# The second attention's class rows computed inside the last image's body instead of behind it

### What does this kernel compute?

```python
def _L1_attn_ref(src, ...):
    ...
    dense_output = ctx @ out_proj_w.T + out_proj_b
    Q = src @ Qp_w.T + Qp_b
    K = src @ Kp_w.T + Kp_b
    V = src @ Vp_w.T + Vp_b
    QK = jnp.einsum('bqr,bkr->bqk', Q, K) / math.sqrt(R)
    aw = jax.nn.softmax(QK, axis=-1)
    kk = max(1, int(s * 0.2))
    topv, topi = jax.lax.top_k(aw, kk)
    sparse_attn = jnp.zeros_like(aw).at[bi, si, topi].set(topv)
    sparse_attn = sparse_attn / (jnp.sum(sparse_attn, axis=-1, keepdims=True) + 1e-09)
    sparse_output = jnp.einsum('bqk,bkd->bqd', sparse_attn, V)
    sig = jax.nn.sigmoid(lam)
    fused = sig * dense_output + (1.0 - sig) * sparse_output
    x = _layernorm(src + fused, ln1_g, ln1_b)
    ...
```

### What was edited?

The class rows' work is wrapped into functions and called in the last image's body (where `more` is false). SyncE issues the load of the scores and that of all the values between `max_rows` and `sums_out` of the last image. VectorE takes the rows' maxima in slot 8 and does the rounds behind slot 17, before `shares`; ScalarE's exponential stands between the heads 10 and 11; TensorE's products run in slot 16 and sum up in bank SB + 2 instead of ST. The last `project` waits for the scaled contexts only behind its sparse part, and 14 of the 17 statistics are aggregated ahead of the last image's sum.

```diff
--- before.py
+++ after.py
@@ -1530,6 +1530,15 @@
                 sp.dma_start(rsb[:, :, :].rearrange("p c n -> p (c n)"),
                              d["fa_rs"].unsqueeze(1).broadcast_to([4, STRIP, QUADS * TOKP])).then_inc(z["rsb_in"], 16)
 
+            def all_class_scores():
+                sp.wait_ge(z["s2row_out"], 16 * BATCH)
+                sp.dma_start(s2c[:, :], d["fa_s2c"]).then_inc(z["s2c_in"], 16)
+
+            def all_values():
+                sp.wait_ge(z["v2_out"], 16 * BATCH)
+                sp.wait_ge(z["st_ps"], N * (BATCH - 1))
+                sp.dma_start(v2all, d["fa_v2"].rearrange("b p c n -> p b c n")).then_inc(z["v2_in"], 16)
+
             def body(u, p, more):
                 if more:
                     strips_out(u + 1, 1 - p, 0, 0, "qh_ready", "q_out", "q_in")
@@ -1544,6 +1553,9 @@
                     class_scores(u + 1)
                     sparse_class_values(u + 1, 1 - p)
                     values_out(u + 1, 1 - p)
+                else:
+                    all_class_scores()
+                    all_values()
                 sums_out(u, p)
                 sums_in(u)
                 if more:
@@ -1569,11 +1581,6 @@
             values_out(0, 0)
             for u in range(BATCH):
                 body(u, u % 2, u + 1 < BATCH)
-            sp.wait_ge(z["s2row_out"], 16 * BATCH)
-            sp.dma_start(s2c[:, :], d["fa_s2c"]).then_inc(z["s2c_in"], 16)
-            sp.wait_ge(z["v2_out"], 16 * BATCH)
-            sp.wait_ge(z["st_ps"], N * (BATCH - 1))
-            sp.dma_start(v2all, d["fa_v2"].rearrange("b p c n -> p b c n")).then_inc(z["v2_in"], 16)
             sp.wait_ge(z["fetched"], 16 * len(loads))
 
         @block.gpsimd
@@ -1791,6 +1798,11 @@
                     last = cp(E2[:, t, 0:TOK], ps[:, SB + 2 + t, 0:TOK], ACT.Exp, bias=nm2[:, t:t + 1],
                               accum_out=sums2[:, t:t + 1])
                 last.then_inc(z["e2_ready"], 1)
+
+            def class_row_probs():
+                act.wait_ge(z["m2c_ready"], 1)
+                cp(E2c[:, 0:TOK], s2c[:, :], ACT.Exp, bias=nm2c[:, 0:1], accum_out=sums2c[:, 0:1]
+                   ).then_inc(z["e2c_ready"], 1)
 
             def turned_weights(u):
                 act.wait_ge(z["wt_ps"], u + 1)
@@ -1827,6 +1839,8 @@
                 probs(u, 10)
                 if more:
                     values(u + 1, 1 - p, 0)
+                else:
+                    class_row_probs()
                 probs(u, 11)
                 if more:
                     values(u + 1, 1 - p, 1)
@@ -1870,8 +1884,6 @@
             turned_maxima(0, 0)
             turned_rows(1)
             staged(act, body)
-            act.wait_ge(z["m2c_ready"], 1)
-            cp(E2c[:, 0:TOK], s2c[:, :], ACT.Exp, bias=nm2c[:, 0:1], accum_out=sums2c[:, 0:1]).then_inc(z["e2c_ready"], 1)
 
         @block.vector
         def _(dve):
@@ -2001,6 +2013,28 @@
                 for t in range(2):
                     nc.vector.bn_stats(mem["bn"][:, ds(2 * u + t, 1), :], zt[:, ds(2 * u + t, 1), :]
                                        ).then_inc(z["vfin"], 1)
+
+            def class_row_max():
+                dve.wait_ge(z["s2c_in"], 16)
+                s(nc.vector.tensor_reduce(nm2c[:, :], s2c[:, :], AX.X, ALU.max, negate=True))
+                s.wait()
+                dve.sem_inc(z["m2c_ready"], 1)
+
+            def class_row_weights():
+                dve.wait_ge(z["e2c_ready"], 1)
+                B8 = slice(0, BATCH)
+                for r in range(ROUNDS):
+                    keep_round(s, r, E2c[:, :], WKc[:, :], top[B8, :], rep[B8, :])
+                kept_weights(s, E2c[:, 0:TOK], WKc[:, 0:TOK], sums2c[:, 0:1], kept[B8, 0:1], r2c[:, 0:1], sg[B8, 1:2])
+                s(ts(WKc[:, 0:TOK], WKc[:, 0:TOK], r2c[:, 0:1], None, ALU.mult))
+                s.wait()
+                dve.sem_inc(z["wkc_ready"], 1)
+                s(ts(d8[:, :], ident[B8, B8], WKc[:, 0:1], None, ALU.mult))
+                dve.wait_ge(z["wct_ps"], 1)
+                for c in range(2):
+                    s(tt(wcm[:, c], bc(ps[:, SB, c * BATCH:(c + 1) * BATCH], 1, BATCH), mem["eye8"][:, :, :], ALU.mult))
+                s.wait()
+                dve.sem_inc(z["wcm_ready"], 1)
 
             def body(u, p, first, more, two):
                 st.unit(u)
@@ -2014,6 +2048,8 @@
                         statistics(u - 1)
                     if sl == 8 and more:
                         class_max(u + 1)
+                    elif sl == 8:
+                        class_row_max()
                     if sl in (8, 9) and more:
                         values(u + 1, 1 - p, sl - 8)
                     if more:
@@ -2028,6 +2064,8 @@
                         keep(u, t, r)
                         if r == ROUNDS - 1:
                             keep_weights(u, t)
+                if not more:
+                    class_row_weights()
                 shares(u)
                 st.end()
 
@@ -2051,33 +2089,17 @@
                     sparse_max(0)
             staged(dve, body)
 
-            dve.wait_ge(z["s2c_in"], 16)
-            s(nc.vector.tensor_reduce(nm2c[:, :], s2c[:, :], AX.X, ALU.max, negate=True))
-            s.wait()
-            dve.sem_inc(z["m2c_ready"], 1)
-            dve.wait_ge(z["e2c_ready"], 1)
-            B8 = slice(0, BATCH)
-            for r in range(ROUNDS):
-                keep_round(s, r, E2c[:, :], WKc[:, :], top[B8, :], rep[B8, :])
-            kept_weights(s, E2c[:, 0:TOK], WKc[:, 0:TOK], sums2c[:, 0:1], kept[B8, 0:1], r2c[:, 0:1], sg[B8, 1:2])
-            s(ts(WKc[:, 0:TOK], WKc[:, 0:TOK], r2c[:, 0:1], None, ALU.mult))
-            s.wait()
-            dve.sem_inc(z["wkc_ready"], 1)
-            s(ts(d8[:, :], ident[B8, B8], WKc[:, 0:1], None, ALU.mult))
-            dve.wait_ge(z["wct_ps"], 1)
-            for c in range(2):
-                s(tt(wcm[:, c], bc(ps[:, SB, c * BATCH:(c + 1) * BATCH], 1, BATCH), mem["eye8"][:, :, :], ALU.mult))
-            s.wait()
-            dve.sem_inc(z["wcm_ready"], 1)
+            dve.wait_ge(z["vfin"], 2 * BATCH - 2)
+            aggregate(nc, mem, range(2 * BATCH - 2))
             add_attention(BATCH - 1)
             statistics(BATCH - 1)
             dve.wait_ge(z["yc_ps"], 1)
-            s(tt(zt[B8, CLS, :], zt[B8, CLS, :], ps[B8, ST, 0:SEQ], ALU.add))
+            s(tt(zt[0:BATCH, CLS, :], zt[0:BATCH, CLS, :], ps[0:BATCH, SB + 2, 0:SEQ], ALU.add))
             s.wait()
             s(nc.vector.bn_stats(mem["bn"][:, CLS, :], zt[:, CLS, :]))
             s.wait()
             dve.wait_ge(z["vfin"], 2 * BATCH)
-            aggregate(nc, mem)
+            aggregate(nc, mem, range(2 * BATCH - 2, TILES))
 
         @block.tensor
         def _(pe):
@@ -2256,10 +2278,10 @@
 
             def project(u, p, done=False):
 
-                pe.wait_ge(z["cn_ready"], u + 1)
                 if done:
                     pe.wait_ge(z["wc_taken"], u + 1)
                 else:
+                    pe.wait_ge(z["cn_ready"], u + 1)
                     pe.wait_ge(z["e0_ready"], 2 * u + 4)
                 pe.wait_ge(z["v2_taken"], 2 * u + 2)
                 pe.wait_ge(z["v2c_in"], 16 * (u + 1))
@@ -2268,9 +2290,24 @@
                     for k in range(2):
                         mm(dst, wT[:, k, cols], v2[:, p, k, :], start=(k == 0), stop=False)
                     mm(dst, wTc[:, cols], v2c[:, p, :], start=False, stop=False)
+                    if done and t == 0:
+                        pe.wait_ge(z["cn_ready"], u + 1)
                     for c in range(QUADS):
                         last = mm(dst, cx[:, p, c, cols], w["o"][:, c, :], start=False, stop=(c == QUADS - 1))
                 last.then_inc(z["proj_ps"], 1)
+
+            def class_rows():
+                pe.wait_ge(z["wkc_ready"], 1)
+                for c in range(2):
+                    last = nc.tensor.transpose(ps[:, SB, c * BATCH:(c + 1) * BATCH], WKc[:, 1 + c * P:1 + (c + 1) * P],
+                                               ident[0:BATCH, 0:BATCH])
+                last.then_inc(z["wct_ps"], 1)
+                pe.wait_ge(z["wcm_ready"], 1)
+                pe.wait_ge(z["v2_in"], 16)
+                for b in range(BATCH):
+                    for c in range(2):
+                        mm(ps[0:BATCH, SB + 2, 0:SEQ], wcm[:, c, b, :], v2all[:, b, c, :], start=(b + c == 0), stop=False)
+                mm(ps[0:BATCH, SB + 2, 0:SEQ], d8[:, :], vc8[:, SEQ:2 * SEQ], start=False, stop=False)
 
             def body(u, p, first, more, two):
                 for sl in range(SLOTS):
@@ -2302,6 +2339,8 @@
                         turn_class_weights(u)
                     if sl == 16 and more:
                         turn_maxima(u + 1, 0, True)
+                    elif sl == 16:
+                        class_rows()
                     if more:
                         for j in HEADS_AT.get(sl, ()):
                             head_scores(u + 1, 1 - p, j)
@@ -2340,22 +2379,10 @@
```

(14 more changed lines are left out.)

### What does the profiler show before the change?

The page is one execution under the profiler, slowest core; times in us unless marked ns, Lnnn a source line. Parts: engine busy times, 40 slices in busy tenths (PEclk is TensorE's granted clock), DMA queues, the critical chain, the costliest instruction groups (busy, mean ns, idle before and its releaser), DMA issues. The chain is left out here.

```text
span 1476.2 us, 21690 instructions
## 1 busy us (share of the span) xinstructions
PE 1118.4 (76%) x6799; PEld 807.9 (55%) x6799; DVE 765.7 (52%) x1788; ACT 384.5 (26%) x951; POOL 452.8 (31%) x527
## 2 busy tenths in 40 slices
PE   0358886750999990359999999999734999779888
PEld 0257774650677660235665665665422899646555
DVE  8955663230122224445556556656512377578885
ACT  0333331000222220114333334333210444222221
POOL 5941010117000007511202202211000577456665
PEclk9989998555899995667779769878657899989999
DMA  6016000102121113144314315414031200000000
GB/s 217 2 41 216 0 0 1 54 15 100 55 64 58 60 48 99 36 77 95 85 34 105 84 32 105 96 37 90 18 74 37 101 0 0 1 1 14 14 7 22
DMA packets 53403, 81.06 MB, mean 55 GB/s; under 512 B 8544, under 2 KB 45736, under 8 KB 52176
## 3 DMA queue, kind: packets, MB, share of 16 engines
q1 hardware_dynamic: 50128, 71.71, 19.1%
q0 software_dynamic: 3200, 8.43, 1.8%
HBM read 52.23 MB, written 27.62 MB: 54 GB/s over the span
## 5 line engine op out<-in xcount | busy, mean ns | idle before, releaser
L1933 DVE TENSOR_REDUCE fa_nm<-fa_ps 128x2 f32<-128x514 f32 x128 | 82.9, 690 | 74.4 <-PE fa_ps L2154 73.6
L1292 PE MATMUL ex_ps<-we_raw,ex_xT 128*128 x320 | 118.3, 494 | 0.0
L1773 ACT ACTIVATE fa_eT<-fa_ps 128x512 f32<-128x512 f32 x128 | 73.6, 590 | 81.7 <-PE fa_ps L2207 80.3
L1086 POOL DMA_INDIRECT ex_got<-y_rows,ex_pos_i x34 | 32.1, 943 | 196.9 <-DMA y_rows<-ex_y 186.8
L2945 PE MATMUL qf_ps<-qf_wg,qf_xT 128*128 128x352 f32 x272 | 89.9, 480 | 2.1 <-ACT qf_xT L2786 1.4
L2154 PE MATMUL fa_ps<-fa_ks,fa_qs 64*128 64x258 f32 x256 | 71.4, 408 | 15.4 <-DMA fa_ks<-fa_qk_rows 10.8
L447 PE MATMUL tk_ps<-tk_u,tk_qb 64*32 64x64 f32 x1024 | 22.8, 266 | 71.4 <-POOLq L314 59.7
L2207 PE MATMUL fa_ps<-fa_qs,fa_ks 66*128 66x256 f32 x256 | 71.3, 373 | 6.9 <-ACT fa_eT L1773 6.9
L1219 DVE COPY ex_hT<-ex_ps 128x384 f32<-128x384 f32 x40 | 22.3, 558 | 100.1 <-PE ex_ps L1301 100.1
L2154 PEld LDWEIGHTS fa_ps<-fa_ks,fa_qs 64*128 64x128 f32 x256 | 50.7, 258 | 40.6 <-issue 23.4
L2945 PEld LDWEIGHTS qf_ps<-qf_wg,qf_xT 128*128 128x128 f32 x272 | 50.6, 194 | 37.3 <-issue 6.6
(11 more groups left out here) (435 smaller groups left out, 2509.3 us busy)
## 6 DMA issues: line engine op xcount, KB each, us to landing
we_raw<-in_L_ffn_W SPq DMA_DIRECT2D x24, 384.0 KB
fa_qs<-fa_qk_rows SPq DMA_DIRECT2D x16, 514.0 KB
fa_ks<-fa_qk_rows SPq DMA_DIRECT2D x32, 257.0 KB, 9.9
x_rows<-tk_zero SPq DMA_DIRECT2D x1, 5120.0 KB, 19.1
ex_xin<-x_rows SPq DMA_DIRECT2D x40, 128.0 KB
y_rows<-ex_y SPq DMA_DIRECT2D x40, 128.0 KB, 1.7
fa_rsb<-fa_rs_rows SPq DMA_DIRECT2D x8, 528.0 KB
fa_qk_rows<-fa_qhl SPq DMA_DIRECT2D x32, 128.5 KB
```

The lines of the kernel that those rows point to most:

```text
L1086: g.indirect_dma_start(out=got[0:n, a, t, :], out_offset=None, in_=y_rows[:, :], in_offset=bass.IndirectOffsetOnAxis(ap=pos_i[0:n, a, t:t ...
L1292: last = mm(ps[:, bank + t % 2, 0:HD], xT[:, t % 2, k, :], raw[:, ds(e, 1), m, k * HD:(k + 1) * HD], start=(k == 0), stop=(k == KC - 1))
L1773: cp(eT[:, j % 8, :], ps[:, ST + j % 2, :], ACT.Exp).then_inc(z["e_ready"], 1)
L1933: nc.vector.tensor_reduce(nm[:, :, j], ps[:, b:b + 2, 0:TOK], AX.X, ALU.max, negate=True).then_inc(z["max_done"], 1)
```

### What were the times without the change?

| | us |
|---|---|
| time before, median of 3 | 1482.91 (1480.83 to 1487.86) |
| the profiled execution's own time | 1477.99 |
| span of its profile | 1476.2 |
| TensorE busy | 1118.4 (76%) |
| VectorE busy | 765.7 (52%) |
| GpSimd busy | 452.8 (31%) |
| ScalarE busy | 384.5 (26%) |

### Did it help?

New time over old: 0.9882, so faster.

The changed kernel takes 1465.19 us (median of 4 runs, 1462.22 to 1468.05) where the kernel before, run beside it, takes 1485.38 (1480.83 to 1489.14). The ratio is 0.9882, with a 95% interval of 0.9848 to 0.9917: 1.2% faster. By the ratio the gain is 17.5 us (12 to 23), by the medians 20.2.

What follows compares the result with a forecast made beforehand. Class rows' chain bounds the stage's end; moved off, the multiply ends at 1106.6, then projection 5.4 or 8.3, class product 1.9, VectorE's tail 1.1: stage ends 1115 to 1118, 17 to 20 us earlier. Forecast 1465 us, range 1459 to 1473.

Steps and rivals of the forecast that it cites:

- The class rows' chain ends last, about 19 us after the shares: End of the attention stage, kernel before: of two chains joining on TensorE, the class rows end about 19 us after the shares.
- VectorE's rounds fit into the body: Last image's body: the rounds fit between VectorE's last kept weight (1073.9) and the end of TensorE's class contexts (1084.7).
- Image 6's shares pay for the 2 MB load of the values: Image 6's fa_rsb load, in front of a projection TensorE waits for: meeting the 2 MB load costs 2.5 us.
- get back the same 2.5 us: Last image's fa_rsb load, at the stage's end: without the 2 MB load there, 2.5 us come back.
- ScalarE's exponential of the class rows: Last image's body, between two of the sixteen heads: it waits for VectorE, costing about 2 us.
- The rest of the projection, behind the shares: Stage's end, after GpSimd's multiply ends at 1106.6: takes 5.4 us, or 8.3 at a slower clock.
- The end of the stage at 1115 to 1118 us: End of the attention stage: comes at 1115 to 1118 instead of 1135.1, 17 to 20 us earlier.
- The forecast of 1465 us itself: Whole kernel: 1465 us, range 1459 to 1473; faster by over 0.5% at chance 0.93.
- The way to slower: Image 6's fa_rsb waits for the whole 2 MB (16 us), last image at half clock (20 us); slower: chance 0.02.
- The 1492 us: Whole kernel's time forecast if the strongest way to slower more than eats the gain; slower had chance 0.02.

### Why was the prediction right?

All stretches here are counted in the last image's part of the attention stage. The body runs from the issue of image 6's row sums to that of image 7's, the last image's; the tail runs from there to VectorE's last aggregate, where the stage ends. The shares are fa_rsb, which GpSimd multiplies into the contexts.

**The main cause.** The kernel went from 1485.38 to 1465.19 us (ratio 0.9882 with an interval of 0.9848 to 0.9917, that is 20.2 us by the medians, 17.5 by the ratio and 12 to 23 by its interval) because the sparse branch of the eight class rows no longer stands at the end of the attention stage. Before, after the last image's sums were issued, two chains ran: the shares (four DMAs through DRAM and GpSimd's multiply, ready after 20.2 us) and the class rows (loads, seven rounds on VectorE, 8.6 us of products), which let the projection start only after 39.6 us. Now the class rows run in the last image's body and under the shares' DMAs, and TensorE waits 5.21 us for the shares. The tail went from 50.65 to 27.96 us. With the class rows' sparse branch left out of the kernel before altogether, it took 1465.68 us, the same as the changed kernel within the scatter: the change hides all of that work but what it costs in the body.

**The class rows' chain ends last, about 19 us after the shares.** This step of the prediction held. It was read from one idle time, TensorE's 29.4 us before the transposes, and from GpSimd's end at 1104.65, and the tail shrank by 22.7 us.

**VectorE's rounds fit into the body, between its last kept weight of image 7 and the end of TensorE's class contexts.** Held, with little room: VectorE had the weights at 1095.8 us, and TensorE came to the transposes at 1096.92. In a kernel whose body was 3.5 us shorter, with the values' load and ScalarE's exponential moved later, TensorE waited 0.86 us for the weights.

**Which half of the change did it.** The prediction did not say, and the runs did. With only the two loads issued early the kernel took 1474.23 us where the kernel before took 1480.92 (ratio 0.9956); with the work in the body and only the values' load put back behind the last shares it took 1476.98 (0.9965). In the traces body and tail together lost 10.2 and 6.6 us, against 19.5 with both; by the ratios it is 6.5 and 5.2 of 17.5.

**Image 6's shares pay for the 2 MB load of the values that now follows them: 2.5 us forecast, 2.0 measured** (9.81 to 11.78 us from issue to GpSimd's start). With the values' load held back until they had arrived, it was 9.59.

**The last image's shares, which the 2 MB no longer follows, get back the same 2.5 us:** 3.15 measured (12.28 to 9.13).

**ScalarE's exponential of the class rows, put between two of the sixteen heads, waits for VectorE: 2 us forecast.** The part of the body that holds it grew by 1.5 us at the same granted clock (0.60 and 0.59), and TensorE waits 1.44 us there for the next head. Moved behind the third group of heads, it left that part 1.9 us shorter, though at a higher clock; the size is open by about a microsecond.

**The length of the body is less sure than these waits.** It was 49.80 us before and 52.98 after, and 46.59 in the kernel with the class rows' sparse branch left out, which runs the body's code of before. So single traces of one body differ by as much as the forecast and measured costs of it.

**The rest of the projection, behind the shares: 5.4 us forecast, or 8.3 at a slower clock.** It took 7.5. TensorE had waited 5.2 us, and its first eight matmul records behind the wait lasted 3.78 us where the next eight of the same kind lasted 1.99, as at the lower and the higher of its levels (1.2 and 2.4 GHz); the granted clock over the 7.5 us was 0.70 of full speed. The figure of 5.4, taken from a projection that followed straight on the products, left this out; 8.3 covered it.

**The end of the stage at 1115 to 1118 us on the clock of the trace of before.** In the trace it is 1124.71, but image 6's sums were issued 9.16 us later there than in the trace of before; counted from them, it is 1115.55. The prediction could rest on the rows of one profile only because everything that it added up lay behind that point.

**The forecast of 1465 us itself.** That the median fell 0.2 us from it is luck: the four executions of the changed kernel spread over 6 us, and the two medians of the kernel before are 1485.38 and 1480.92. What was foreseen is the gain of 17 to 20 us, against 17.5 by the ratio.

**The way to slower** (image 6's shares waiting for the whole 2 MB, 16 us, and TensorE, idle meanwhile, running the last image at half its clock, 20 us more) did not come: the shares took 2.0 us longer, not 16, since they had been issued first, and the granted clock of the body was 0.63 against 0.60 before. The 1492 us that the prediction gave for it does not follow from its terms: 36 us of cost less 17 to 20 of gain, on 1482.9, is about 1500.

### What carries over to other kernels?

Behind the last pass of a pipelined loop, look for two chains that start together: find the one that is only DMA latency, and put the other under it or into the pass ahead, its loads and its work both, since the later of the two sets the end. Look at the issue order on a queue even for 8 KB: here a small load that starts a long chain stood behind a large one and was usable only with it. That moving it alone ahead would have paid is not shown, since every run that moved it moved something else too. What is moved into the body has a price there, so look at which waits its transfers meet and between which instructions of a busy stream it stands; and compare traces from the last common point, not from zero, as the same code drifted by 9 us, and take even that with care, as one body of unchanged code took 49.80 us in one trace and 46.59 in another.

### What was not expected of the hardware?

- A small load came as late as the large one ahead of it. The 8 KB of scores, issued 0.61 us after a 528 KB load on the same queue, were usable 11.8 us later, 0.14 us after that load. The 2 MB were issued 0.60 us behind them, and no run separates what came from the load ahead and what from the one behind. The Trainium skill (DMA: Bandwidth & Descriptors, Queues, rings and completion order) says that each DMA engine takes the descriptors of a queue in ring order; the trace agrees. It also says that completion need not be in order of issue, and no run here shows that.
- The load ahead is not untouched by the one behind: a 2 MB load issued 0.7 to 1.9 us behind the 528 KB one slowed it, by 2.0 to 3.2 us, in all the kernels in which it followed (11.78, 11.94, 12.19 and 12.28 us against 8.74 to 9.86).
- The 528 KB load of the shares kept about a quarter of the DMA engines busy. With the class rows left out it has the queue to itself, and from 1100 to 1102 us of that trace the DMA share was 0.24 (four of 16 engines would be 0.25) at 91 GB/s. The kernel writes the source of this load as four rows, each repeated 32 times. The shares' load is now on the path that ends last, so it would be the next thing to try; no run gave it another shape, and the cause of the low share is not shown.

```profile
core 0: us, PE busy (x) PEld busy (x) DVE busy (x) ACT busy (x) POOL busy (x), PEclk, DMA share, GB/s
1100.00:1102.00 2.00, 0.00 (x0) 0.00 (x0) 0.00 (x0) 0.00 (x0) 0.00 (x0) 0.50 0.24 91
...
```
- VectorE's multiplication of an 8x257 tile took 2.13 us instead of 0.34 when it was issued 0.37 us after the start of GpSimd's 2.35 us multiply; it ended 0.15 us after that. This is one instance, and a multiplication of an 8x1 tile, issued 0.13 us after the same start, kept its 0.20 us. The top-8 searches and replacements beside the same multiply in the kernel before kept their 0.42 and 0.40 us. The Trainium skill (SBUF — State Buffer, Who interferes with whom) has it that the two engines share one pair of ports, which an instruction holds whole, and names the multiplication by a scalar (`tensor_scalar`) among those that can need it; the trace agrees.
